# Channel mix: the key and gate products as three passes over high and low halves

**Profile.** One profiled execution on the slowest core, in us unless ns is written; L12 is line 12 of the kernel. 1 busy time (PEld: TensorE's weight loads), 2 busy tenths in 40 slices (PEclk: granted clock), 3 DMA queues, 4 the chain that ended last, 5 costly groups with the idle time before them and its releaser, 6 DMA issues. The chain is left out here.

```text
span 3288.9 us, 46600 instructions
## 1 busy us (share of the span) xinstructions
PE 2845.6 (87%) x16210; PEld 2195.6 (67%) x16210; DVE 1833.3 (56%) x3589; ACT 1460.4 (44%) x2386; POOL 863.2 (26%) x663
## 2 busy tenths in 40 slices
PE   3598888875967999949999999999999587699998
PEld 1255555544746777747888888888888444488887
DVE  3589999854855666653433444344443331366665
ACT  1333433314643444425555555555555361254554
POOL 0055666644762111101101011010110110033332
PEclk9799999987988999979999999999999798899999
DMA  1111111012431111030001011010000217613220
GB/s 44 32 32 39 39 39 38 26 52 94 140 112 39 40 38 38 32 124 13 24 16 39 5 33 32 6 38 13 26 26 1 63 58 269 240 60 97 78 76 26
DMA packets 148496, 183.89 MB, mean 56 GB/s; under 512 B 7747, under 2 KB 141973, under 8 KB 143264
## 3 DMA queue, kind: packets, MB, share of 16 engines
q1 hardware_dynamic: 148384, 182.45, 17.1%
HBM read 123.71 MB, written 58.72 MB: 55 GB/s over the span
## 5 line engine op out<-in xcount | busy, mean ns | idle before, releaser
L1143 DVE TENSOR_TENSOR gl_gp_lo<-gl_g,gl_gp_hi 128x512 fp32r<-128x512 f32 x384 | 281.5, 734 | 579.7 <-ACT gl_gp_hi L1137 317.0
L1130 ACT ACTIVATE gl_g<-gl_pg,gl_b 128x512 f32<-128x512 f32 x384 | 262.6, 684 | 337.3 <-PE gl_pg L78 335.4
L76 PE MATMUL gl_pg<-gl_hp_hi,gl_w_lo 128*128 128x512 f32 x768 | 305.7, 398 | 0.0
L77 PE MATMUL gl_pg<-gl_hp_lo,gl_w_hi 128*128 128x512 f32 x768 | 304.3, 396 | 0.0
L78 PE MATMUL gl_pg<-gl_hp_hi,gl_w_hi 128*128 128x512 f32 x768 | 304.2, 396 | 0.0
L1137 ACT ACTIVATE gl_gp_hi<-gl_g 128x512 fp32r<-128x512 f32 x384 | 243.3, 634 | 12.2
L2240 POOL TENSOR_TENSOR hy_pm<-hy_pm 128x1024 f32<-128x1024 f32 x64 | 166.7, 2605 | 175.1 <-DVE hy_pm L2391 175.1
L873 DVE TENSOR_TENSOR la_sT<-la_pS,la_causal 128x512 f32<-128x512 f32 x256 | 158.6, 683 | 81.6 <-PE la_pS L991 81.6
L76 PE MATMUL gl_pH<-gl_gp_hi,gl_w_lo 128*128 128x512 f32 x512 | 202.5, 396 | 0.0
L77 PE MATMUL gl_pH<-gl_gp_lo,gl_w_hi 128*128 128x512 f32 x512 | 202.5, 396 | 0.0
L78 PE MATMUL gl_pH<-gl_gp_hi,gl_w_hi 128*128 128x512 f32 x512 | 202.5, 396 | 0.0
(11 more groups left out here) (306 smaller groups left out, 6995.4 us busy)
## 6 DMA issues: line engine op xcount, KB each, us to landing
g_tw<-expert_rows_dram SPq DMA_DIRECT2D x16, 1024.0 KB, 5.8
batch_weights<-g_mw SPq DMA_DIRECT2D x16, 1024.0 KB, 9.1
bm_raw<-batch_weights SPq DMA_DIRECT2D x16, 1024.0 KB, 7.3
hy_x<-u_dram SPq DMA_DIRECT2D x16, 512.0 KB, 3.6
hy_x<-u_dram SPq DMA_DIRECT2D x8, 1024.0 KB, 5.5
x_after<-hy_zy SPq DMA_DIRECT2D x8, 1024.0 KB, 4.4
cm_x<-x_after SPq DMA_DIRECT2D x16, 512.0 KB, 3.9
cm_x_res<-x_after SPq DMA_DIRECT2D x16, 512.0 KB, 4.6
```

The source lines that it names most:

```text
L76: pe.matmul(out, w_lo, x_hi, start=start, stop=False)
L77: pe.matmul(out, w_hi, x_lo, start=False, stop=False)
L1130: act.activation(self.g[s][:, :], self.pg[s][:, :], ACT.Gelu_apprx_tanh, bias=bias).then_inc(self.g_done, 1)
L1143: dve.tensor_tensor(self.gp[s][1][:, :], self.g[s][:, :], self.gp[s][0][:, :].bitcast(F32), ALU.subtract).then_inc(self.lo_done, 1)
```

**Timings so far.**

- device time, median of 3: 3284.23 us (3283.92 to 3285.67)
- device time of the profiled execution: 3290.68 us
- its span in the profile: 3288.9 us
- mean granted TensorE clock: 0.941
- whole span, busy: TensorE, VectorE, ScalarE, GpSimd: 87%, 56%, 44%, 26%
- channel mix: first weight load issued: at 755.23 us
- channel mix: first key matmul: at 777.9 us
- 755 to 970 us, busy: TensorE, VectorE, ScalarE, GpSimd: 183.99, 153.55, 116.12, 144.34 us

**Task.**

```python
xr = mu_r * x + (1.0 - mu_r) * x_prev
xk = mu_k * x + (1.0 - mu_k) * x_prev
r = jax.nn.sigmoid(jnp.einsum('btc,dc->btd', xr, W_r))      # gates
k = jnp.einsum('btc,dc->btd', xk, W_k)                      # keys
k_act = jnp.square(jax.nn.relu(k))
out = r * jnp.einsum('btc,dc->btd', k_act, W_v)             # values
...
x = x + _layernorm(_L0_ffn_ref(_layernorm(x, axis=-1), ...), axis=-1)
```

**Patch.** The weights of keys and gates are loaded through a staging tile and split into fp32r halves once, before the blocks begin. For each block ScalarE writes the high half of each mixed input (one 128x1024 activation for the keys, one for the gates), and VectorE subtracts it from the mixed input to give the low half (one 128x1024 operation each). The keys and gates are then three matmuls per tile, with float32 accumulation in PSUM, where there was one float32 matmul. The two high stages stand on ScalarE behind the relu, the two low stages on VectorE between the front statistics and the gate product. The values stay as they were.

```diff
-        wr = ph.sb("wr", [P, DH, D])
-        wk = ph.sb("wk", [P, DH, D])
+        wr = ph.pair("wr", [P, DH, D])
+        wk = ph.pair("wk", [P, DH, D])
...
-                     [(mu[:, 0, :], mu_r), (mu[:, 1, :], mu_k),
-                      (flat(wr), W_r), (flat(wk), W_k), (flat(wv), W_v)])
+                     [(mu[:, 0, :], mu_r), (mu[:, 1, :], mu_k), (flat(wv), W_v)],
+                     [(tuple(flat(w) for w in wk), W_k), (tuple(flat(w) for w in wr), W_r)])
...
+        halves = {m: [ph.pair(f"half_{m}{b}", [P, DH, BLK]) for b in range(2)] for m in "rk"}
...
+            def high(n):
+                m = "kr"[n]
+
+                def stage(p, par):
+                    i = 2 * p + par
+                    act.wait_ge(mix_done, 2 * i + n + 1)
+
+                    wait(act, (k_done, r_done)[n], i - 1)
+                    act.activation(halves[m][par][0][:, :, :], mixed[m][par][:, :, :],
+                                   ACT.Identity).then_inc(hi_done, 1)
+                return stage
...
                 do(0, relu)
+                do(1, high(0))
+                do(1, high(1))
                 do(-2, lambda p, par: back.apply(act, z[par], z[par], p, par))
                 do(0, sigmoid)
...
-                wait(dve, r_done, i - 1)
+                wait(dve, lo_done, 2 * (i - 1))
...
+            def low(n):
+                m = "kr"[n]
+
+                def stage(p, par):
+                    i = 2 * p + par
+                    dve.wait_ge(hi_done, 2 * i + n + 1)
+
+                    wait(dve, (k_done, r_done)[n], i - 1)
+                    hi, lo = halves[m][par]
+                    dve.tensor_tensor(lo[:, :, :], mixed[m][par][:, :, :], hi[:, :, :].bitcast(F32),
+                                      ALU.subtract).then_inc(lo_done, 1)
+                return stage
...
                 do(1, mix)
                 do(3, front_stats)
+                do(1, low(0))
+                do(1, low(1))
                 do(-1, gate)
...
-                pe.wait_ge(mix_done, 2 * i + 1)
+                pe.wait_ge(lo_done, 2 * i + 1)
...
-                        mm = pe.matmul(pK[m][:, :], wk[:, k, m * P:(m + 1) * P], mixed["k"][par][:, k, :],
-                                       start=k == 0, stop=k == DH - 1)
+                        mm = three_pass(pe, pK[m][:, :], tuple(w[:, k, m * P:(m + 1) * P] for w in wk),
+                                        tuple(x[:, k, :] for x in halves["k"][par]), k == 0, k == DH - 1)
...
-                pe.wait_ge(mix_done, 2 * i + 2)
+                pe.wait_ge(lo_done, 2 * i + 2)
 
                 wait(pe, sig_done, i)
-                token_major(pR, mixed["r"][par], wr, r_done)
+                for t in range(TT):
+                    ts = slice(t * P, (t + 1) * P)
+                    for k in range(DH):
+                        mm = three_pass(pe, pR[t // 2][:, t % 2, :], tuple(x[:, k, ts] for x in halves["r"][par]),
+                                        tuple(w[:, k, :] for w in wr), k == 0, k == DH - 1)
+                mm.then_inc(r_done, 1)
```

More of the change, by code:

```diff
@@ L384, in channel_mix @@
         mix_done = ph.sem("mix")
+        hi_done, lo_done = ph.sem("mix_hi"), ph.sem("mix_lo")
         k_done = ph.sem("k")
```

**Effect.** About level: a run takes 0.3% more time than it did.

The changed kernel takes 3295.17 us (3292.01 to 3296.12, 7 runs), the kernel before in the same runs 3285.67 us (3281.33 to 3287.91): a ratio of 1.003, 95% interval 1.002 to 1.0041. It is slower by some 10 us, a third of the 33 us that were forecast. The profiled execution took 3296.12 us, its span is 3294.3 us; the one profiled before lay 5 us over its median, so the two spans differ by 5.4 us only.

What follows compares the result with a forecast made beforehand. The prediction took VectorE to replace TensorE as the channel mix's limit: +32 us over 16 blocks, some +4 us at the start, about -2 us at the drain, given as +33 us, 3317 us (3297 to 3338 us).

Steps and rivals of the forecast that it cites:

- the 33 us that were forecast: Whole kernel: predicted slowdown of +33 us, to 3317 us, with chance 0.89 for slower.
- TensorE limits most of the stage before: Channel mix before the change: TensorE busy for all 30.00 us of a 30 us stretch, VectorE for 25.40.
- TensorE's block falls by 1.3 us, to 9.9 us: Keys and gates on TensorE: three passes shorten each block; 16 blocks would gain 21 us if that set the stage.
- two subtractions of 1.225 us per block: VectorE in the channel mix: low halves add 2.45 us per block, priced from the same operation in the attention stage.
- VectorE's block becomes 13.2 us, 2 us more than now: Channel mix: 9.5 us work, 2.45 subtractions, some 0.5 between dependent operations, 0.7 slowing; 16 blocks give +32 us.
- its strongest way to the other side: Gate mixing leaves GpSimd's square: 21 us back, time about 3283 or 3276 us; chances 0.05 faster, 0.06 within 0.2%.
- A term of 0.7 us per block for subtractions slowed by GpSimd's sum: VectorE in the channel mix: new subtractions stand where GpSimd's residual sum falls, adding 0.7 us per block.
- 9.5 us of VectorE's work per block: VectorE in the channel mix before the change: 25.40/30 of a block of about 11.2 us.
- its terms of 32, 4 and -2 us: Whole kernel: VectorE's longer blocks +32, weight splitting and longer way to first keys +4, faster drain passes -2; stated sum +33.
- some 2 us net for start and drain together: Channel mix ends: some 4 us added by weight splitting and later first keys, about 2 us back at the drain.
- Splitting the weights: Channel mix start: priced with the longer way from mixed input to first keys, together some 4 us.

**Why the prediction had the direction right and the size wrong.**

The main cause of the measured +10 us: making the high and low halves lengthens the chain of mixings on VectorE, from 166.7 to 175.3 us between the first and the last of the stage's 16 blocks, and the 1.2 us per block that three passes save on TensorE buy nothing against it. With the halves made and the plain matmuls put back the kernel took 1.0037 of before, with the three passes 1.003.

That TensorE's gain is lost has this reason: beside TensorE ran a second chain, a ring of VectorE and GpSimd (front statistics, norm factors, residual sum, `dx`, mixing, and the next front statistics). In the middle of the stage it took 12.08 us per block against TensorE's 11.22 us, but it had started quicker, and the two ended almost together. TensorE waited for mixings only towards the end, 2.3 us in all. Four kernels show it. Without the subtractions, with the three passes kept, the kernel took 1.0023 of before, with 12.14 us per block. With the ring opened alone (the sum put ahead of the front factors) it took 1.0001. With both, and the back norm moved between the two high halves on ScalarE, it took 0.9961: 14 us faster. And the changed kernel with plain matmuls put back had the same 12.22 us per block as with three passes.

Point by point:

- The forecast said that TensorE limits most of the stage before. That was right as far as it went: keys started 11.21 or 11.22 us apart from the second block to 887.67 us. What it left out is that VectorE waited 33.2 us for `dx` in the same stage, 6.7 of them before its first mixing, so a second chain of the same length was running. An engine that is full is a limit only as far as no other chain takes as long.
- It said that TensorE's block falls by 1.3 us, to 9.9 us. Right: 9.98 us where it did not wait.
- It said that VectorE gets two subtractions of 1.225 us per block. Right: they took 1.222 us for the keys, and 1.422 us for the gates, where two of the 16 fell beside GpSimd's square.
- It said that VectorE's block becomes 13.2 us, 2 us more than now, which makes +32 us. This step failed. From the fourth block time to the last but one it was 11.3 to 11.5 us where the mixing for the gates did not meet GpSimd's square, and 13.1 to 13.2 us where it did, in four blocks; the mean of the nine steady ones was 12.22 us. "Now" was not 11.2 us for VectorE in that stretch either, but 12.08 us, with nearly 2 us of it a wait for `dx`. Over the whole stage the mixings went from 11.1 to 11.7 us per block, and that is +8.6 us in place of +32.
- Within that step the mixing was mis-sized most. The forecast took VectorE's work from a stretch in which the mixing for the gates met the square in every block, and kept it so. Of 16 pairs of mixings for the gates, 13 took some 3.05 us beside GpSimd's square before, and 5 after, and VectorE got 13.1 us back. The text had this as its strongest way to the other side, with 21 us; it came to a good half, and is one reason why the loss was 10 us and not 33. Moving the square to ScalarE, which ends the other collisions, brought the steady block to 11.51 us and the kernel to 1.0016 of before.
- A term of 0.7 us per block for subtractions slowed by GpSimd's sum was too large: two of 32 subtractions were slowed, to 2.85 us each and by the square, 3.3 us in the stage or 0.2 us per block. Something near it came from elsewhere: a 128x4 operation of the back norm went from 0.48 to 0.91 us, 0.4 us per block.
- Its working has two slips. 9.5 us of VectorE's work per block multiplies VectorE's busy share by TensorE's 11.2 us; with VectorE's own 12.08 us per block it is 10.2 us. And its terms of 32, 4 and -2 us add up to 34, not 33. Neither explains the miss: the first makes the forecast longer still.
- The rest of the loss lies where no steady block is. The nine steady blocks account for 1.3 us, the first five block times for 4.9 us (49.5 to 54.5 us), of which 1.4 us are left without the subtractions, and the last one for 2.4 us (8.5 to 10.9 us), which is there without the subtractions too (11.8 us). The forecast had some 2 us net for start and drain together. In a stage of 16 blocks they weigh more than the nine blocks in the middle.
- Splitting the weights was priced with the start; it cost nothing: from the first weight load to the first load of x 5.8 us after, 6.2 us before.

The subtractions were cheap because VectorE had been waiting and because the mixing came off the square. With each of them made twice the kernel took 1.0187 of before, 3.4 us more per block. With one subtraction per block (the change for the keys alone) the steady block was longer than in the whole change, 13.01 us against 12.22: GpSimd's power on 128x4, inside the ring, went from 1.01 to 1.83 us beside the subtraction, as it did in the whole change, and every steady mixing still met the square.

What stays open: the single costs in the first five blocks were not taken apart, and without the subtractions the kernel was still 1.0023 of before, so how the 10 us divide between high and low halves is not shown. Neither was the order of the back norm and the high halves on ScalarE tried by itself. Whether a third buffer for the output tile, which would let the sum leave the ring without falling beside VectorE's front norm and subtractions, turns the 14 us into a gain for the whole computation was not tried.

**What to carry to other kernels.**

Before pricing the relief of a full engine, look for who else waits in the same stretch: a wait of 33 us for one producer, ring-shaped in the timeline, was here the sign of a second chain as long as the first, and relief of either alone was worth nothing. Compare the chains over the whole stage, from the first block to the last, since one that is slower per block may have started earlier. Work put into an engine's wait can be nearly free up to the length of the wait, but only if it does not slow the producer that is being waited for, as the subtraction for the keys alone did. With few iterations, price the first and the last ones as stages of their own.

**What the runs showed of the hardware.**

Some operations of VectorE and GpSimd hold each other up as wholes, one operation by another. Two pairs of blocks of the changed kernel, first with the square starting beside the first of two mixings, then beside the second (timelines of VectorE and GpSimd, merged):

```profile
866.38 3.04 DVE L526 SCALAR_TENSOR_TENSOR cm_mix_r<-cm_dx,cm_mu,cm_xT 128x512 f32<-128x512 f32 x2
866.47 2.40 POOL L445 TENSOR_TENSOR cm_ka<-cm_kr 128x1024 f32<-128x1024 f32 x1
...
876.24 1.89 POOL L437 TENSOR_TENSOR cm_dx<-cm_xT 128x1024 f32<-128x1024 f32 x1
877.05 1.11 DVE L259 TENSOR_SCALAR cm_back_nm<-cm_back_mv 128x4 f32<-128x4 f32 x1
...
879.59 1.41 DVE L526 SCALAR_TENSOR_TENSOR cm_mix_r<-cm_dx,cm_mu,cm_xT 128x512 f32<-128x512 f32 x2
880.35 2.40 POOL L445 TENSOR_TENSOR cm_ka<-cm_kr 128x1024 f32<-128x1024 f32 x1
...
882.96 1.23 DVE L539 TENSOR_TENSOR cm_half_k_lo<-cm_mix_k,cm_half_k_hi 128x1024 fp32r<-128x1024 f32 x1
883.08 1.97 POOL L269 TENSOR_TENSOR cm_front_scale<-cm_front_ve,c_mhalf 128x4 f32<-128x4 f32 x1 [0.34 <-DVE cm_front_ve L260]
```

In the first the second mixing waits for the square's end and the pair takes 3.04 us; in the second the square comes 0.76 us into the pair, not 0.09, the mixing is not slowed at all, and the square has 2.40 us where it takes 1.89 us alone. So here a collision costs VectorE nearly a whole operation of GpSimd or nothing, by who starts first. Not every operation collides: four statistics operations on VectorE took 1.41 us beside the sum before (857.58 us) and 1.39 us with GpSimd idle (854.12 us). Where there is a collision it hits the smallest operations hardest: 128x4 on VectorE took 1.11 us beside `dx` and 0.17 us alone, and GpSimd's power on 128x4 took 1.97 us beside a subtraction and 1.01 us alone. The profile counts these waits as busy time, so VectorE's 29.2 us of 30 are not all work.

The Trainium skill, in "SBUF — State Buffer", section "SBUF: two separate sides", says of the port pair that the two engines share that it is "an exclusive lock, not a bandwidth split": of a VectorE operation in a two-port mode or with two inputs in SBUF, and an operation of GpSimd, the one that starts first has it for the whole instruction. The trace agrees for the mixing, which has two inputs in SBUF: 3.04 us and 1.41 us for the same pair of operations, and nothing in between in the steady blocks.

The Trainium skill, in "Perfetto Trace Analysis", section "Identifying the Most-Contended Engine", says of the most contended engine "Optimize this engine first." It judges TensorE by its weight loads among others, not by its busy time; by that VectorE, with 25.40 of 30 us before, stood ahead of TensorE's weight loads with 22.07 us. Here neither choice alone was enough: TensorE relieved alone (without the subtractions) gave 1.0023 of before, and VectorE relieved to 19 to 21 us of 30 in the kernel before (the square on ScalarE, small norm operations on GpSimd) gave 1.0004.
